# New fixed orders of the same steps on five engines, and a new table of PSUM banks, in a two-layer transformer kernel

**Profiler page.** One profiled execution on the slowest core, in us unless ns is written; L12 is line 12 of the kernel. 1 busy time (PEld: TensorE's weight loads), 2 busy tenths in 40 slices (PEclk: granted clock), 3 DMA queues, 4 the chain that ended last, 5 costly groups with the idle time before them and its releaser, 6 DMA issues.

```text
span 251.8 us, 6727 instructions
## 1 busy us (share of the span) xinstructions
PE 239.2 (95%) x2398; PEld 216.6 (86%) x2398; DVE 197.1 (78%) x591; ACT 159.8 (63%) x290; POOL 169.5 (67%) x226
## 2 busy tenths in 40 slices
PE   8898999999999999999999999989989999999991
PEld 8797898878789889999999997676678998999980
DVE  2459995968967576997989999999998619866674
ACT  4583169297788979637654367847797963655451
POOL 8584031837876762979929349887877975965663
PEclk9999999999999999999999999999999999999997
DMA  5967767773132342244555024464001000010003
GB/s 152 261 172 201 182 183 210 214 178 127 51 122 84 97 156 88 83 129 146 166 172 144 3 64 118 141 187 132 4 4 45 0 4 0 3 42 1 3 0 125
DMA packets 23312, 26.39 MB, mean 105 GB/s; under 512 B 3184, under 2 KB 18288, under 8 KB 23280
## 3 DMA queue, kind: packets, MB, share of 16 engines
q1 hardware_dynamic: 23136, 25.71, 35.8%
q10 hardware_dynamic: 144, 0.26, 0.4%
HBM read 12.20 MB, written 1.05 MB: 53 GB/s over the span
## 4 chain that ended last, share of the span: by engine, by line
PE 73%; DVE 7%; DMA 7%; ACT 4%; issue 4%; SPq 2%; POOL 2%; POOLq 0%; ACTq 0%; DVEq 0%
PE psum L566 10%; PE psum L567 9%; PE psum L568 9%; PE psum L741 6%; PE psum L742 6%; PE psum L686 5%; PE psum L661 5%; DMA x<-x_nat 3%; PE psum L775 3%; PE psum L776 2%; PE psum L629 2%; PE psum L689 2%; PE psum L664 2%; PE psum L633 2%; DMA k_stack<-k_part 2%
## 5 line engine op out<-in xcount | busy, mean ns | idle before, releaser
L857 ACT ACTIVATE probs<-psum 128x768 f32<-128x768 f32 x64 | 48.8, 808 | 12.4 <-PE psum L664 10.3
L1264 POOL TENSOR_TENSOR hidden<-hf,hidden 128x512 fp32r<-128x512 f32 x24 | 31.3, 1310 | 16.1 <-ACT hidden L899 16.0
L1224 POOL TENSOR_SCALAR_AFFINE_SELECT probs<-probs 128x512 f32<-128x512 f32 x48 | 30.9, 654 | 11.0 <-ACT probs L857 10.3
L1009 DVE TENSOR_REDUCE block_max<-psum 128x6 f32<-128x768 f32 x32 | 28.6, 944 | 2.6 <-PE psum L633 2.5
L661 PE MATMUL psum<-q_stack,k_stack 98*128 98x256 bf16 x128 | 28.3, 275 | 1.8 <-ACT probs L857 1.4
L1109 DVE SCALAR_TENSOR_TENSOR hf<-th,psum 128x512 f32<-128x512 f32 x28 | 19.1, 681 | 12.1 <-ACT th L888 4.3
L1020 DVE CUSTOM_DVE_ANT_0 masked<-psum,mask 128x256 bf16<-128x256 f32 x64 | 26.5, 415 | 1.3 <-issue 0.7
L566 PE MATMUL psum<-xT_hi,gu_hi 128*128 128x256 f32 x88 | 25.5, 289 | 0.0
L567 PE MATMUL psum<-xT_lo,gu_hi 128*128 128x256 f32 x88 | 24.9, 283 | 0.0
L568 PE MATMUL psum<-xT_hi,gu_lo 128*128 128x256 f32 x88 | 24.9, 283 | 0.0
L664 PE MATMUL psum<-q_stack,k_stack 98*128 98x128 bf16 x128 | 24.6, 218 | 0.0
(11 more groups left out here) (168 smaller groups left out, 897.6 us busy)
## 6 DMA issues: line engine op xcount, KB each, us to landing
q_stack<-q_part SPq DMA_DIRECT2D x48, 128.0 KB, 2.8
k_stack<-k_part SPq DMA_DIRECT2D x48, 128.0 KB, 2.5
raw<-f SPq DMA_DIRECT2D x24, 256.0 KB, 2.8
raw<-a SPq DMA_DIRECT2D x8, 256.0 KB, 4.1
raw<-f0gu SPq DMA_DIRECT2D x4, 352.0 KB, 4.5
x<-x_nat SPq DMA_DIRECT2D x4, 256.0 KB, 6.6
raw<-f0dn SPq DMA_DIRECT2D x3, 256.0 KB, 3.8
out<-x SPq DMA_DIRECT2D x3, 256.0 KB, 2.3
```

The source lines that it names most:

```text
L857: nc.scalar.activation(probs[(n - 1) % 4][:, :, :], place(key)[:, :, 0:T + P], ACT.Exp, scale=SC).then_inc(exp_done, 1)
L1009: nc.vector.tensor_reduce(block_max[b % 2][:, 2 * i:2 * i + 2, 1:4], both(key)[:, :, 0:3 * P].rearrange("p j (c t) -> p j c t", t=P), mybi ...
L1224: pool.affine_select(out=diag, in_=diag, compare_op=ALU.is_ge, fill=0.0, base=0, pattern=[[0, 2], [0, 2], [1, P]], channel_multiplier=-1). ...
L1264: pool.tensor_tensor(hidden[(n - 1) % NHID][1][:, :, :], hf[n % 2][:, :].rearrange("p (a t) -> p a t", a=2), hidden[(n - 1) % NHID][0][:, ...
```

**Old kernel.**

| what | us |
|---|---|
| time, median of 3 (252.44, 253.97, 252.57) | 252.57 |
| profiled execution: span from the first to the last instruction | 251.8 |
| TensorE (PE) busy | 239.2 (95%) |
| VectorE (DVE) busy | 197.1 (78%) |
| GpSimd (POOL) busy | 169.5 (67%) |
| ScalarE (ACT) busy | 159.8 (63%) |

**Task.**

```python
x = _layernorm(x + _L0_attn_ref(x, w_project, w_out))          # causal softmax attention
x = _layernorm(x + _L0_ffn_ref(x, gate_w, up_w, down_w, gate_s, up_s, down_s))   # 704 wide, silu(g) * u
x = _layernorm(x + _L1_attn_ref(x, Wq, bq, Wk, bk, Wv, bv, Wo, bo))
x = _layernorm(x + _L1_ffn_ref(x, W_up, W_gate, W_down))       # 1024 wide, weights made ternary first
```

**Patch.** The five lists and the table of banks are replaced; nothing else differs. Each list holds the same steps as before. A range such as `S:003-7` is five steps in a row; the new lists break more of them up. Cut to the middle of the list of TensorE and of VectorE, where the second layer's attention begins and runs, and the first line of the banks:

```diff
 TENSOR_STEPS = """
...
-    O:020 ST:036-7 TS:100 XT:010 D:001-2 PV:032-3 GU:010-1 XT:020 XT:100 GU:012 TS:101 O:030 QK:100-1 D:010-2 GU:020
-    XT:030 GU:021-2 XT:110 GU:030 QK:110-1 GU:031 S:100-1 D:020 S:102 D:021-2 S:103-4 GU:032 V:100 S:105-6 D:030
-    XT:120 CB:100 S:107 S:110 D:031-2 S:111-2 QK:120-1 MX:100 V:110 S:113-4 V:120 TS:102 S:115 XT:130 ST:100 S:116-7
-    ST:101 QK:130 ST:102-3 MX:110 QK:131 ST:104-5 PV:100-1 S:120 ST:106-7 S:121-3 PV:102 ST:110 PV:103 S:124
-    ST:111-3 S:125-6 V:130 S:127 PV:110 ST:114-5 MX:120 PV:111 ST:116 S:130 ST:117 S:131 O:100 PV:112-3 S:132 ST:120
...
+    PV:033 XT:100 GU:012 TS:102 GU:020 QK:100 O:030 QK:101 GU:021 D:010-1 XT:030 D:012 GU:022 GU:030 S:100-1 GU:031
+    XT:110 S:102 D:020 S:103 QK:110 S:104 D:021 QK:111 S:105 D:022 GU:032 D:030 S:106-7 V:100 XT:120 D:031 MX:100
+    S:110 D:032 QK:120-1 S:111 ST:100 S:112 V:110 ST:101 S:113 ST:102-3 S:114 XT:130 S:115 ST:104 PV:100 S:116
+    ST:105 PV:101 S:117 ST:106 S:120 QK:130 MX:110 S:121 PV:102 ST:107 V:120 S:122-3 PV:103 ST:110 S:124 QK:131
+    ST:111 V:130 ST:112-3 PV:110 S:125 CB:100 S:126 ST:114-5 S:127 PV:111 ST:116 MX:120 ST:117 S:130-1 O:100 PV:112
...
 VECTOR_STEPS = """
...
-    GU:020-1 TERN:104 XT:110 TERN:105 GU:022 GU:030 HL:022 QK:110-1 TERN:106 S:100 GU:031 S:101-2 D:020 S:103-4
-    GU:032 S:105-6 XT:120 HL:032 S:107 S:110 D:030 S:111 CB:100 S:112 QK:120-1 MX:100 S:113-5 XT:130 S:116-7
-    TERN:107 QK:130 TS:102 QK:131 MX:110 UT:100 S:120-3 UT:101 S:124 IV:100-1 S:125-7 YB:100 TERN:108 MX:120 UT:110
...
+    HL:012 TERN:102 GU:020 QK:101 TS:102 TERN:103 GU:021 XT:030 D:010 GU:022 TERN:104 S:100 GU:030 HL:022 TERN:105
+    S:101 XT:110 GU:031 S:102 TERN:106 QK:110 S:103-4 QK:111 D:020 S:105 GU:032 S:106-7 HL:032 TERN:107 XT:120
+    MX:100 S:110 D:030 QK:120 S:111-2 QK:121 S:113-5 XT:130 S:116-7 S:120 UT:100 MX:110 S:121 QK:130 S:122 IV:100
+    UT:101 TERN:108 IV:101 S:123-4 QK:131 YB:100 S:125-7 CB:100 UT:110 MX:120 S:130-1 O:100 S:132 UT:111 S:133-5
...
 BANKS = """
-    0 1 2 3 4 5 6 7 1 0 2+3 4+5 6+7 1 2+3 4+5 6+7 0+1 2+3 4 6+7 0+1 5 2 6+7 0+1 3+4 5 6+7 0+1 23 4+5 67 01 23 45 6 7
...
+    0 1 2 3 4 5 6 7 0 1 2+3 4+5 6+7 0 2+3 4+5 6+7 2+3 0 4+5 6+7 2 3+4 5 6+7 1 4+5 2+3 0+1 67 45 2+3 67 01 4+5 2 67
...
```

More of the change, by code:

```diff
@@ L103 @@
-    XT:030 GU:021-2 XT:110 GU:030 QK:110-1 GU:031 S:100-1 D:020 S:102 D:021-2 S:103-4 GU:032 V:100 S:105-6 D:030
-    XT:120 CB:100 S:107 S:110 D:031-2 S:111-2 QK:120-1 MX:100 V:110 S:113-4 V:120 TS:102 S:115 XT:130 ST:100 S:116-7
-    ST:101 QK:130 ST:102-3 MX:110 QK:131 ST:104-5 PV:100-1 S:120 ST:106-7 S:121-3 PV:102 ST:110 PV:103 S:124
-    ST:111-3 S:125-6 V:130 S:127 PV:110 ST:114-5 MX:120 PV:111 ST:116 S:130 ST:117 S:131 O:100 PV:112-3 S:132 ST:120
-    S:133 ST:121-3 S:134-5 PV:120 S:136 ST:124 S:137 ST:125 XT:200 PV:121 ST:126-7 MX:130 GU:100-1 PV:122-3 O:110
@@ L108 @@
-    ST:130-1 GU:102-3 ST:132-3 XT:210 D:100-1 ST:134-5 PV:130-1 GU:110 ST:136-7 D:102 O:120 PV:132-3 GU:111-3 XT:220
-    D:103 D:110-1 O:130 D:112-3 GU:120-2 XT:230 GU:123 GU:130-1 D:120-2 GU:132-3 D:123 D:130-3
+    QK:000 XI:010 QK:001 XI:020 QK:010 XI:030 QK:011 QK:020-1 QK:030 S:000-2 V:000 S:003-6 QK:031 S:007 S:010 V:010
+    S:011 MX:000 S:012 V:020 S:013-5 ST:000-1 S:016 ST:002-3 S:017 PV:000 ST:004 PV:001 MX:010 ST:005 S:020-1
+    ST:006 S:022 ST:007 PV:002 S:023 V:030 PV:003 ST:010 S:024-5 ST:011 S:026 ST:012-4 PV:010 S:027 ST:015 PV:011
@@ new lines @@
+    ST:016 S:030 MX:020 S:031 PV:012 S:032 ST:017 S:033 O:000 ST:020-1 PV:013 ST:022 S:034 ST:023 S:035-7 PV:020
+    XT:000 ST:024 PV:021 ST:025-6 MX:030 GU:000 PV:022 ST:027 ST:030 O:010 ST:031 PV:023 GU:001 ST:032-3 GU:002
+    PV:030 O:020 ST:034 PV:031 XT:010 TS:100 ST:035-6 D:000 ST:037 D:001-2 GU:010 XT:020 TS:101 PV:032 GU:011
+    PV:033 XT:100 GU:012 TS:102 GU:020 QK:100 O:030 QK:101 GU:021 D:010-1 XT:030 D:012 GU:022 GU:030 S:100-1 GU:031
+    XT:110 S:102 D:020 S:103 QK:110 S:104 D:021 QK:111 S:105 D:022 GU:032 D:030 S:106-7 V:100 XT:120 D:031 MX:100
@@ new lines @@
+    S:110 D:032 QK:120-1 S:111 ST:100 S:112 V:110 ST:101 S:113 ST:102-3 S:114 XT:130 S:115 ST:104 PV:100 S:116
+    ST:105 PV:101 S:117 ST:106 S:120 QK:130 MX:110 S:121 PV:102 ST:107 V:120 S:122-3 PV:103 ST:110 S:124 QK:131
+    ST:111 V:130 ST:112-3 PV:110 S:125 CB:100 S:126 ST:114-5 S:127 PV:111 ST:116 MX:120 ST:117 S:130-1 O:100 PV:112
+    ST:120-2 S:132 PV:113 ST:123 S:133-4 ST:124 S:135 PV:120 XT:200 ST:125-6 PV:121 S:136 ST:127 S:137 GU:100
+    MX:130 PV:122 GU:101 PV:123 O:110 ST:130-1 GU:102 ST:132-3 GU:103 D:100 XT:210 PV:130 ST:134 D:101 GU:110
@@ L110 @@
+    PV:131 ST:135 D:102 ST:136 O:120 ST:137 GU:111-2 PV:132 XT:220 D:103 PV:133 D:110 GU:113 GU:120-1 D:111 O:130
+    GU:122 D:112 GU:123 D:113 XT:230 D:120-1 GU:130-2 D:122 GU:133 D:123 D:130-3
 """
 SCALAR_STEPS = """
-    XPARTS:000 PREPA:000-1 QK:000 XPARTS:010 QK:001 SPLIT:000-1 QK:010 XPARTS:020 XPARTS:030 QK:011 SPLIT:010
-    PREPA:002 SPLIT:011 PREPA:003 QK:020-1 SPLIT:020-1 QK:030 V:000 QK:031 V:010 MX:000 SPLIT:030 V:020 PREP0:000-1
-    ST:000-3 MX:010 SPLIT:031 ST:004-7 PREP0:002-3 V:030 ST:010-3 MX:020 YT:000 ST:014-5 PREP0:004 ST:016 PREP0:005
@@ L115 @@
[L115 to L124, removed]
+    PREPA:000 XPARTS:000 PREPA:001 QK:000 SPLIT:000 XPARTS:010 QK:001 XPARTS:020 SPLIT:001 QK:010 XPARTS:030
@@ new lines @@
+    SPLIT:010 QK:011 QK:020 SPLIT:011 PREPA:002-3 SPLIT:020 QK:021 V:000 SPLIT:021 QK:030 PREP0:000 QK:031 MX:000
+    SPLIT:030 V:010 PREP0:001 V:020 ST:000-1 PREP0:002 ST:002-3 PREP0:003 ST:004 MX:010 ST:005 SPLIT:031 ST:006-7
+    PREP0:004 V:030 ST:010-1 PREP0:005 ST:012-4 PREP0:006 ST:015-6 YT:000 PREP1:000 MX:020 PREP1:001 ST:017
+    ST:020-3 LN:000 PREP1:002 XT:000 ST:024-5 MX:030 AB:100 ST:026 YT:010 GU:000 ST:027 AB:101-2 HI:000 ST:030-1
+    AB:103 YT:020 GU:001 AB:104 ST:032-3 GU:002 AB:105 LN:010 ST:034 HI:001 AB:106 ST:035 XT:010 HI:002 AB:107-8
@@ new lines @@
+    LN:020 ST:036-7 AB:109 GU:010 AB:1010 LN:100 HI:010 XT:020 AB:1011 XT:100 YT:030 GU:011-2 HI:011 QK:100 HI:012
+    SPLIT:100 QK:101 GU:020-1 LN:030 SPLIT:101 HI:020 XT:030 HI:021 GU:022 HI:022 GU:030 LN:110 XT:110 GU:031
+    QK:110 HI:030-1 SPLIT:110 QK:111 GU:032 SPLIT:111 LN:120 HI:032 CV:100 XT:120 MX:100 CV:101 PREP1:003 QK:120
+    V:100 QK:121 ST:100 SPLIT:120 LN:130 ST:101 SPLIT:121 ST:102-3 V:110 XT:130 ST:104-6 MX:110 QK:130 ST:107 V:120
+    CV:102 ST:110 SPLIT:130 CV:103 QK:131 ST:111 V:130 ST:112 SPLIT:131 CV:104 ST:113 YT:100 ST:114-5 MX:120
@@ L125 @@
+    ST:116-7 ST:120-3 LN:200 ST:124 XT:200 ST:125-6 CV:105-6 ST:127 MX:130 YT:110 GU:100-1 CV:107 HI:100 ST:130-1
+    HI:101 ST:132 GU:102 LN:210 GU:103 ST:133 XT:210 ST:134 HI:102 YT:120 ST:135 HI:103 ST:136-7 GU:110-1 LN:220
+    HI:110-1 GU:112 XT:220 GU:113 HI:112 GU:120 YT:130 HI:113 GU:121 HI:120 LN:300 HI:121 GU:122 LN:230 GU:123
+    HI:122 XT:230 GU:130 HI:123 GU:131 HI:130-1 GU:132-3 HI:132-3 LN:310 LN:320
 """
 VECTOR_STEPS = """
-    XPARTS:000 PREPA:000-1 XPARTS:010 QK:000-1 QK:010 XPARTS:020 XPARTS:030 QK:011 QK:020 PREPA:002 QK:021 PREPA:003
@@ L128 @@
[L128 to L132, removed]
@@ L133 @@
-    GU:020-1 TERN:104 XT:110 TERN:105 GU:022 GU:030 HL:022 QK:110-1 TERN:106 S:100 GU:031 S:101-2 D:020 S:103-4
-    GU:032 S:105-6 XT:120 HL:032 S:107 S:110 D:030 S:111 CB:100 S:112 QK:120-1 MX:100 S:113-5 XT:130 S:116-7
-    TERN:107 QK:130 TS:102 QK:131 MX:110 UT:100 S:120-3 UT:101 S:124 IV:100-1 S:125-7 YB:100 TERN:108 MX:120 UT:110
-    S:130-1 O:100 UT:111 IV:110 S:132-6 IV:111 S:137 XT:200 UT:120 YB:110 TERN:109 IV:120 TERN:1010 MX:130 GU:100-1
-    UT:121 O:110 TERN:1011 IV:121 GU:102-3 YB:120 XT:210 O:120 UT:130-1 IV:130-1 GU:110-1 YB:130 GU:112-3 XT:220
@@ L138 @@
-    D:100 O:130 D:110 GU:120-1 XT:230 GU:122-3 GU:130-3 D:120 DT:130-1 NT:130-1
+    PREPA:000 XPARTS:000 PREPA:001 QK:000 XPARTS:010 QK:001 XPARTS:020 QK:010-1 XPARTS:030 QK:020 PREPA:002-3
+    QK:021 S:000-7 S:010 MB:000 QK:030-1 MX:000 S:011-7 MB:010 UT:000 MX:010 IV:000 S:020-1 SCALES:000 S:022
+    PREP0:004 S:023 PREP0:005 UT:001 S:024-5 IV:001 S:026 YM:000 PREP0:006 YM:001 S:027 YB:000 MB:020 UT:010
+    S:030-1 MX:020 S:032 IV:010 S:033 O:000 UT:011 S:034-7 IV:011 MB:030 XT:000 YM:010-1 MX:030 YB:010 UT:020
@@ new lines @@
+    GU:000 IV:020 YM:020 UT:021 IV:021 YM:021 YB:020 O:010 GU:001-2 O:020 UT:030 XT:010 IV:030 HL:002 YM:030 TS:100
+    D:000 GU:010 XT:020 UT:031 IV:031 XT:100 YM:031 TERN:100 TS:101 YB:030 GU:011 TERN:101 GU:012 QK:100 O:030
+    HL:012 TERN:102 GU:020 QK:101 TS:102 TERN:103 GU:021 XT:030 D:010 GU:022 TERN:104 S:100 GU:030 HL:022 TERN:105
+    S:101 XT:110 GU:031 S:102 TERN:106 QK:110 S:103-4 QK:111 D:020 S:105 GU:032 S:106-7 HL:032 TERN:107 XT:120
+    MX:100 S:110 D:030 QK:120 S:111-2 QK:121 S:113-5 XT:130 S:116-7 S:120 UT:100 MX:110 S:121 QK:130 S:122 IV:100
@@ L139 @@
+    UT:101 TERN:108 IV:101 S:123-4 QK:131 YB:100 S:125-7 CB:100 UT:110 MX:120 S:130-1 O:100 S:132 UT:111 S:133-5
```

(24 more changed lines are left out.)

**Estimate beforehand.** TensorE was taken to bound the kernel, busy 239.2 of 251.8 us. Gains of 1.0 us from earlier score steps and 0.6 from other idle TensorE gave 252.57 - 1.6 = 251.0 us, range 248.3 to 253.6.

**Effect.** The edit cost 3.1% of the run time.

The new orders are slower: 261.53 us (median of 4 runs, 260.32 to 262.42) against 253.27 us for the kernel before on the same chip; the ratio is 1.0311, with a 95% interval of 1.0256 to 1.0367. The profiled execution took 260.32 us, the fastest of the four, with a span of 258.4 us, 6.6 us more than the span before. So the traces show 6.6 of the 8.3 us between the medians.

The account below looks back on a forecast made before the run.

Parts of the forecast that it names:

- The step that failed first: Whole kernel: work itself stays, so an order can reach only some 4.6 us of idle TensorE, 2.22 in 150 to 180 us.
- The second: Stage 150 to 180 us, second attention layer's row maxima: VectorE, not TensorE, is tight, busy 28.98 of 30 us.
- the 1.0 us of gain: Stage 150 to 180 us: starting the second layer's score steps a step or two earlier gains 1.0 us.
- The third: TensorE's idle time outside 150 to 180 us: 0.6 us gained of the other 2.4 us within reach.
- the start and the end stay as they were: 0 to 12 us and from 240 us on: same steps and dependence, TensorE idle 2.03 and 5.97 us, before and after.
- The rival of the prediction: At S:130, key projection QK:131 only three score steps ahead: TensorE stands for one more copy landing, 2.87 us, giving 253.8 us.

**Why the prediction was wrong.**

The prediction was 251.0 us with a range of 248.3 to 253.6; measured were 261.53 us, 3.1% slower than before. The main cause that a run shows is that TensorE's new list splits all pairs of PV steps (probabilities by values), of which twelve ran their two halves one behind the other before. With just these twelve pairs split in the otherwise old kernel the time was 256.62 us against 253.75, ratio 1.0103 (1.0049 to 1.0156), a third of the loss. In the trace the rest is mostly that TensorE waits more, 17.2 us instead of 13.9, on VectorE and on the copies of the row maxima among others; runs show this in part only.

Point by point:

- The step that failed first: that an order can reach only some 4.6 us of TensorE's idle time, as the work itself stays. The matmuls did stay, but not the time TensorE needs for them: its busy time rose from 239.2 to 244.0 us for the same 2398 instructions. Timed from the first matmul of a step to that of the next, the time that steps take longer for the kind of step behind them was 13.1 instead of 10.3 us. Nearly all of that growth is PV, with 64 ways into or out of it instead of 40: 0.67 us for a PV step with a PV step behind it, 0.79 with a score step behind it, and 0.09 more for the score step ahead of it. The Trainium skill, in "TensorEngine Tiling (Array Packing)", section Key Properties, says that a change of the tiling mode drains TensorE. The traces agree that such a change costs: PV's matmuls use 32 columns of the array (shape 128*32), all its neighbours 128, and each way in or out costs about 0.1 us. A full-width step with the same fp32 operands started 0.05 us behind a score matmul, a PV step 0.15. That it is a drain no line shows.
- The second: that VectorE, and not TensorE, is the tight engine in 150 to 180 us, so that a gain there hangs on it. It was 97% busy in that stage, but it wasn't the limit. With its row maxima taken over half the scores, VectorE was busy 20.0 us less in the old kernel, and the time was 253.23 against 253.07 us, ratio 0.9989 (0.9955 to 1.0023). So the 1.0 us of gain that was put on starting the scores earlier had no ground. In the new kernel VectorE did take its first second-layer score 1.9 us earlier (125.6 against 127.5 us) and its last one 7.3 us later.
- The third: 0.6 us of gain from the remaining idle time. Waits rose by 3.3 us instead. Lines of TensorE waiting for VectorE, none before, come to 3.6 us in the new kernel's view of waits (1.6 + 0.6 + 0.4 + 0.4 and three of 0.2); waits for the copies of row maxima come to 1.6 us.
- That the start and the end stay as they were: the end did (6.8 and 6.7 us from TensorE's last step on), while TensorE idled 2.68 us of the first 12 us instead of 2.03.
- The rival of the prediction, one more late landing of the key copies at S:130, the first score step of the last batch element, for 253.8 us: that wait didn't come. The waits for those copies fell from 1.5 us to none that the view lists, and TensorE waited for those of the row maxima instead. These took no longer than before (median 2.3 us against 2.2, longest 3.6 against 3.5, for the high parts), but the new order left less time for them. The direction of this rival was right, its mechanism and size were not.

How the loss of 8 us divides, as far as the runs go: 2.9 us by medians for the split PV pairs, shown in the old order. About 0.9% more (0.2 to 1.7), some 2.4 us, for waits on row maxima and their copies: with each row maximum taken over half of its scores and without the wait for the landing of its copy, the new kernel went from a ratio of 1.0311 to 1.0168 and the old one from 1.00 to 0.9951. If the two parts add up, about 3 us are left, and their cause stays open: in the trace there are many waits of about 1 us and less for VectorE and ScalarE, spread over the kernel. Neither the table of banks nor any list but TensorE's was changed alone. No stage holds the loss: with the new order up to about 92 us only, the time was already 257.45 us (1.0136), and with the new order only after 100 us it was 261.87 (1.0340), a 2.5 us wait near the joint included. Nor can the parts be taken back singly. Joining 11 of the PV pairs again in the new kernel gave 260.62 us (1.0307): in the traces changes of kind cost 1.9 us less and waits 3.2 more, though that execution was one of the slower ones of its kernel. The likely reason, not shown by a run, is that the other lists are laid around the split pairs.

**What to carry to other kernels.**

Where a fixed order of TensorE is laid out, the time of a step depends on its neighbour: count the places where the tiling of the array changes, and keep steps of a narrow tiling together before looking at idle time, since this cost hides in the busy time. An engine that is 97% busy for a while isn't thereby the limit; cut its work and see. And an order that is fitted tightly on all engines may not be repaired by one list alone: here what TensorE saved on its changes of kind, its waits took.

**What the runs showed of the hardware.**

A PV step of 16 fp32 records with 32-column tiles took 0.67 to 0.68 us to the next PV step and 0.79 us to a step with 128 columns; a 98*128 score matmul of 128 columns passed on to its like after 0.06 us and to a PV step after 0.15 us. A full-width fp32 step started 0.05 us after such a score matmul. The granted clock was 1.00 in this stage (60 to 90 us) of both kernels, so this is not the clock. The landing of a row-maximum copy took 3.62 us at 164.24 us in the new kernel, issued 0.6 us behind its sibling and followed at once by stacked copies of 2.84 us of issue time; the trace doesn't tell which of the two made it late, and in the kernel before one such copy took 3.5 us as well.
